# Matrix records of a chunk: 128 consecutive rows loaded by SyncE and a one-hot product in place of a gather by GpSimd

**Trace summary.** The page is one execution under the profiler, slowest core; times in us unless marked ns, Lnnn a source line. Parts: engine busy times, 40 slices in busy tenths (PEclk is TensorE's granted clock), DMA queues, the critical chain, the costliest instruction groups (busy, mean ns, idle before and its releaser), DMA issues.

```text
span 8238.9 us, 134814 instructions
## 1 busy us (share of the span) xinstructions
PE 5535.6 (67%) x42197; PEld 4085.8 (50%) x42197; DVE 4558.3 (55%) x10086; ACT 1856.6 (23%) x5994; POOL 4978.1 (60%) x5265
## 2 busy tenths in 40 slices
PE   3666766666755555555553677768767877787777
PEld 3656665666635554545553222223245655555555
DVE  5888888888846666766662100000035555555555
ACT  2333333333331111111110000000023333333333
POOL 1777777777727777777777111101137777777776
PEclk6666566666575666666655899999966566666666
DMA  6444444444453333333331899999932222222222
GB/s 194 91 90 90 91 91 89 91 91 93 89 166 68 69 68 69 71 70 68 69 67 26 362 426 404 426 426 408 426 130 82 82 81 82 81 82 81 83 81 69
DMA packets 793838, 1178.90 MB, mean 143 GB/s; under 512 B 618927, under 2 KB 646992, under 8 KB 765806
## 3 DMA queue, kind: packets, MB, share of 16 engines
q1 hardware_dynamic: 615242, 914.73, 33.7%
q0 software_dynamic: 172528, 250.30, 13.5%
q10 hardware_dynamic: 5684, 9.22, 0.4%
HBM read 922.11 MB, written 258.33 MB: 143 GB/s over the span
## 4 chain that ended last, share of the span: by engine, by line
POOL 48%; issue 20%; DMA 16%; PE 10%; DVE 3%; ACT 1%; ACTq 0%; POOLq 0%; DVEq 0%; SPq 0%
POOL arena L505 48%; DMA arena<-B_d 12%; PE ps L982 4%; DMA arena<-tab,idx 2%; PE ps L935 2%; PE ps L922 1%; PE ps L894 1%; PE ps L1009 1%; POOL arena L514 1%; DMA tab<-arena 1%; DMA emb_d<-pair 1%; PE ps L1044 0%; PE ps L1016 0%; DVE pair L1257 0%; PE ps L1033 0%
## 5 line engine op out<-in xcount | busy, mean ns | idle before, releaser
L505 POOL DMA_INDIRECT arena<-tab,idx x4992 | 4730.3, 948 | 1803.4 <-issue 1641.1
L935 PE MATMUL ps<-arena 128*128 128x64 f32 x6656 | 1280.4, 372 | 1168.2 <-DMA arena<-tab,idx 1143.5
L935 PEld LDWEIGHTS ps<-arena 128*128 128x128 f32 x6656 | 1219.6, 283 | 1255.4 <-issue 1010.9
L922 PE MATMUL ps<-arena 128*64 128x98 f32 x15872 | 1315.7, 343 | 490.5 <-ACT arena L700 298.8
L922 PEld LDWEIGHTS ps<-arena 128*64 128x64 f32 x15872 | 1123.3, 202 | 624.6 <-issue 388.3
L982 PE MATMUL ps<-arena,ev 128*64 128x512 f32 (+1 forms) x4836 | 1101.1, 602 | 365.5 <-DMA arena<-B_d 276.8
L542 POOL DMA_INDIRECT ev<-emb_d,dvI x186 | 175.1, 942 | 1248.1 <-PE ps L982 1028.2
L982 PEld LDWEIGHTS ps<-arena,ev 128*64 128x64 f32 x4836 | 390.8, 143 | 1075.5 <-issue 735.2
L1243 DVE TENSOR_TENSOR arena<-relT,ps 128x1024 f32<-128x1024 f32 x624 | 758.8, 1216 | 112.8 <-issue 109.8
L1352 DVE COPY pair<-ps 128x512 f32<-128x512 f32 x9 | 5.7, 684 | 1426.5 <-PE ps L982 1426.5
L1286 DVE TENSOR_TENSOR arena<-arena,ps 128x784 f32<-128x784 f32 x784 | 754.7, 963 | 0.0
(11 more groups left out here) (224 smaller groups left out, 4404.0 us busy)
## 6 DMA issues: line engine op xcount, KB each, us to landing
arena<-B_d SPq DMA_DIRECT2D x186, 3136.0 KB, 24.8
B_d<-arena SPq DMA_DIRECT2D x248, 784.0 KB
arena<-tab,idx POOLq DMA_INDIRECT x4992
arena<-rel_d SPq DMA_DIRECT2D x208, 256.0 KB
tab<-arena SPq DMA_DIRECT2D x26, 1024.0 KB, 3.9
attr_s<-arena SPq DMA_DIRECT2D x13, 512.0 KB, 3.0
arena<-attr_s SPq DMA_DIRECT2D x208, 32.0 KB
emb_d<-pair ACTq DMA_DIRECT2D x3, 1664.0 KB, 15.6
```

The costliest lines, as they stand in the source:

```text
L505: pool.indirect_dma_start(gat[:, r, k * width:(k + 1) * width], None, table, bass.IndirectOffsetOnAxis(ap=idx[:, r, k:k + 1], axis=0)).the ...
L922: ins = pe.matmul(ps[3 + j % 2][a * KP:(a + 1) * KP, i2 * KC:(i2 + 1) * KC], Lw[:, j % 2, t, :], Rc[:, j % 2, t, :], start=True, stop=True)
L935: ins = pe.matmul(ps[6 + r % 2][:, k * D:(k + 1) * D], S[:, r % 2, k, :], gat[:, r, k * D:(k + 1) * D], start=True, stop=True)
```

**Old kernel.**

- median of the runs: 8243.32 us
- the profiled execution: 8240.63 us
- its span, first to last instruction: 8238.9 us
- mean granted clock of TensorE: 0.682 of 2.4 GHz
- POOL busy: 4978.1 us (60%)
- DVE busy: 4558.3 us (55%)
- PE busy: 5535.6 us (67%), at the profile's modelled ends
- ACT busy: 1856.6 us (23%)
- DMA queue of SP, hardware: 914.73 MB, 33.7% of 16 engines' span
- DMA queue of POOL, software: 250.30 MB, 13.5%

**Reference program.**

```
L0:  segment_sum(h[src] @ W_msg + b_msg, dst) + h @ W_self + b_self, then divided by its length per node
L1:  segment_sum over edges of (h[src] @ W_rel[edge_type]), 16 relations
L2:  three hops emb = segment_sum(edge_weight * emb[src], dst); mean of h and the three
L3:  per edge a three-layer MLP of (x_source[src], x_target[dst], edge_attr) gives e >= 0;
     segment_sum(e * x_source[src], dst) + x_target
```

**Patch.** SP loads 128 consecutive rows of `rec2_d` per chunk, from the tile t0 in which the chunk's first pair lies (`t0R`, loaded into a register). A record now has three more numbers than fields: the first and the last pair of its tile and d0. VectorE turns the first two into a one-hot `rec_oh` (record by pair); TensorE multiplies d0 by it to get the pairs' nodes and, after VectorE has noted these, the four fields by it, which leaves columns by pair as the transposes did; ScalarE copies four fields instead of three, and VectorE compares and weights the copy. Destinations are kept relative to d0, which takes one more step of VectorE over all records in the set-up. GpSimd's record gathers go away. The steps stand behind positions 3, 5, 7, 9 and 12 of the chunk before.

```
-    RW2 = 4 * P + 1
+    RW2 = 4 * P + 3
...
+            def matrix_rows(c):
+
+                wait(sp, s_["recT"], c)
+                sp.reg_load([t0_reg], t0R[0:1, bass.ds(c, 1)])
+                t0 = sp.snap(t0_reg, min_val=0, max_val=STEPS - P)
+                sp.dma_start(recs, rec2_d[bass.ds(t0, P), :]).then_inc(s_["recs_in"], 16)
+
+            sp.wait_ge(s_["rec2_out"], 16)
+            sp.wait_ge(s_["tix_ok"], 1)
+            matrix_rows(0)
+
             def matrix_out(n):
 
                 def quarters(c):
+                    matrix_rows(c + 1)
                     for r in range(R):
...
-            def matrix_rows(c, b):
-
-                pool.wait_ge(s_["tix_ok"], c + 1)
-                wait(pool, s_["recT"], c - 1)
...
-                pool.indirect_dma_start(recb[:, b, :], None, rec2_d,
-                                        bass.IndirectOffsetOnAxis(ap=tcol2[:, b:b + 1], axis=0)).then_inc(rec_g[b], 16)
...
                         rows_of_group(n, i, r, table, D)
-                        ahead = next_chunk(parts[r], 2)
-                        if ahead:
-                            matrix_rows(*ahead)
...
-            matrix_rows(0, 0)
...
-                act.copy(cols[:, h, :], ps[1][:, 0:3 * P]).then_inc(s_["cols_ok"], 1)
+                act.copy(cols[:, h, :], ps[1][:]).then_inc(s_["cols_ok"], 1)
...
-            def record_columns(c, h):
-
-                pe.wait_ge(s_["wm_ok"], c + 1)
+            def record_nodes(c):
+
+                pe.wait_ge(s_["oh_ok"], c + 1)
                 wait(pe, s_["cols_ok"], c)
-                for f in range(3):
-                    g0 = (0, 1, 3)[f] * P
-                    ins = pe.transpose(ps[1][:, f * P:(f + 1) * P], recb[:, h, g0:g0 + P], ident[:])
+                pe.matmul(ps[1][:, 0:1], rec_oh, recs[:, 4 * P + 2:4 * P + 3], start=True, stop=True).then_inc(s_["q_ps"], 1)
+
+            def record_columns(c):
+
+                pe.wait_ge(s_["q_ok"], c + 1)
+                for f in range(4):
+                    ins = pe.matmul(ps[1][:, f * P:(f + 1) * P], recs[:, f * P:(f + 1) * P], rec_oh, start=True, stop=True)
                 ins.then_inc(s_["recT"], 1)
...
+                        ahead = next_chunk(parts[r], 5)
+                        if ahead:
+                            record_nodes(ahead[0])
                         ahead = next_chunk(parts[r], 9)
                         if ahead:
-                            record_columns(*ahead)
+                            record_columns(ahead[0])
...
-            dve.tensor_tensor(rec2f[:, :, 4 * P], df[:, :, 0], start2[:], ALU.subtract)
+            dve.tensor_copy(rec2f[:, :, 4 * P], start2[:])
+            dve.tensor_tensor(rec2f[:, :, 4 * P + 1], start2[:], cnt2[:], ALU.add)
+            chain(dve.tensor_tensor(rec2f[:, :, 4 * P + 2], df[:, :, 0], start2[:], ALU.subtract))
+            per_tile = rec2f[:, :, 4 * P + 2:4 * P + 3].to_broadcast([P, NC, P])
+            dve.tensor_tensor(dstv, dstv, per_tile, ALU.subtract)
...
+            def record_ends(c):
+
+                dve.wait_ge(s_["recs_in"], c * 16 + 16)
+                dve.tensor_scalar(ends[:], recs[:, 4 * P:4 * P + 2], c128[:, bass.ds(c, 1)], None, ALU.subtract).then_inc(s_["row_d"], 1)
+                dve.wait_ge(s_["row_d"], c * 4 + 1)
+                dve.tensor_scalar(begun_oh, iotaN[:], ends[:, 0:1], None, ALU.is_ge).then_inc(s_["row_d"], 1)
+                dve.wait_ge(s_["row_d"], c * 4 + 2)
+                dve.scalar_tensor_tensor(rec_oh, iotaN[:], ends[:, 1:2], begun_oh, ALU.is_lt, ALU.mult).then_inc(s_["oh_ok"], 1)
+
+            def record_nodes(c):
+
+                dve.wait_ge(s_["q_ps"], c + 1)
+                dve.tensor_tensor(dcolAll[:, bass.ds(c, 1)], ps[1][:, 0:1], stepV[:, bass.ds(c, 1)], ALU.add).then_inc(s_["q_ok"], 1)
+
             def record_weights(c, h):
 
-                dve.wait_ge(rec_g[h], (c + (2 - h)) * 8)
...
+                dve.wait_ge(s_["cols_ok"], c + 1)
+                d2, w = cols[:, h, 2 * P:3 * P], cols[:, h, 3 * P:4 * P]
+                dve.scalar_tensor_tensor(d2, d2, c128[:, bass.ds(c, 1)], iotaN[:], ALU.subtract, ALU.is_equal).then_inc(s_["row_d"], 1)
+                dve.wait_ge(s_["row_d"], c * 4 + 3)
+                dve.tensor_tensor(d2, d2, w, ALU.mult).then_inc(s_["row_d"], 1)
...
-                        ahead = next_chunk(parts[r], 6)
+                        ahead = next_chunk(parts[r], 3)
+                        if ahead:
+                            record_ends(ahead[0])
+                        ahead = next_chunk(parts[r], 7)
+                        if ahead:
+                            record_nodes(ahead[0])
+                        ahead = next_chunk(parts[r], 12)
                         if ahead:
                             record_weights(*ahead)
```

More of the change, by code:

```diff
@@ L134, in gnn_kernel @@
         h2 = sb("h2", [P, 2, G * D // 2])
-        pc_flat = part(max(2 * STEPS, 2 * G * (KP + KC) + 6 * P))
+        pc_flat = part(max(2 * STEPS, 2 * G * (KP + KC) + 8 * P))
         t3_words = 3 * NB * D // 2
@@ L142, in gnn_kernel @@
         Rc = pc_flat[:, 2 * G * KP:2 * G * (KP + KC)].rearrange("p (h s k) -> p h s k", h=2, s=G)
-        cols = pc_flat[:, 2 * G * (KP + KC):2 * G * (KP + KC) + 6 * P].rearrange("p (h f) -> p h f", h=2)
+        cols = pc_flat[:, 2 * G * (KP + KC):2 * G * (KP + KC) + 8 * P].rearrange("p (h f) -> p h f", h=2)
         Bb = arena[:].rearrange("p (u w) -> p u w", u=BUFS)
         stg = part(2 * QS * G // 2 * KC).rearrange("p (h x) -> p h x", h=2)
-        recb = part(2 * RW2).rearrange("p (h j) -> p h j", h=2)
+        zero_flat = part(EA * P)
+        recs = part(RW2)
+        begun_oh = part(P)
+        rec_oh = part(P)
         HS = part(2 * BG * DA).rearrange("p (h f) -> p h f", h=2)
@@ L156, in gnn_kernel @@
         low2 = stg_flat[:, R * G * P // 2 + G * D:R * G * P // 2 + G * D + G * D // 2]
-        tcolAll = sb("tcolAll", [P, KP], I32)
-        tcol2 = sb("tcol2", [P, 2], I32)
+        t0R = sb("t0R", [1, KP], I32)
+        c128 = sb("c128", [P, NCH])
+        ends = sb("ends", [P, 2])
         dcolAll = sb("dcolAll", [P, NCH])
-        dcur = sb("dcur", [P, 1])
         dvI = sb("dvI", [P, NCH], I32)
@@ L242, in gnn_kernel @@
         gather_ok = [sem(f"gather_ok{r}") for r in range(R)]
-        rec_g = [sem(f"rec_g{h}") for h in range(2)]
         b_out = [sem(f"b_out{h}") for h in range(2)]
@@ L270, in gnn_kernel @@
         EREST = (E - TF * P) * EA
-        assert 0 < EREST and STEPS - TF - 1 <= P and P * EA <= 2 * RW2
+        assert 0 < EREST and STEPS - TF - 1 <= P
         RC, RJ = REST // P, REST % P
@@ L950, in _ @@
             pe.wait_ge(s_["proj_mv"], NJ * BG)
-            pe.wait_ge(s_["tix_ok"], 2)
+            pe.wait_ge(s_["tix_ok"], 1)
             def columns(c, h):
@@ L963, in _ @@
             pe.wait_ge(s_["iota_ok"], 1)
-            record_columns(0, 0)
+            record_nodes(0)
+            record_columns(0)
             segment(0)
@@ L1223, in _ @@
             dve.wait_ge(s_["tile_ps"], 1)
-            chain(dve.tensor_copy(tcolAll[:], ps[5][:, 0:KP]))
-            chain(dve.tensor_copy(tcol2[:], tcolAll[:, 0:2]))
-            dve.sem_inc(s_["tix_ok"], 2)
+            dve.tensor_scalar(t0R[:], ps[5][0:1, 0:KP], float(STEPS - P), None, ALU.min).then_inc(s_["tix_ok"], 1)
             dve.wait_ge(s_["rec2_out"], 16)
@@ L1275, in matrix_part @@
                 if j == 0:
-                    dve.wait_ge(s_["cols_ok"], c + 1)
+                    dve.wait_ge(s_["row_d"], c * 4 + 4)
                 u = c * SUBS + j
@@ L1309, in message_pass @@
                 dve.wait_ge(s_["acc_ok"], (n + 1) * NG * G)
+            record_ends(0)
+            record_nodes(0)
             record_weights(0, 0)
```

14 lines of the change are left out of this document (4 added, 10 removed).

**Forecast.** GpSimd's gather issue, one per 1.25 us, was taken as the bound: -76 + 8.5 (start) + 2 (later end of pass one) + 2 (port) = -63.5 us from 8243.3, forecast 8180; range 8164 to 8215.

**Outcome.** The kernel now needs 0.61% less time.

The changed kernel took 8195.8 us (median of four, 8186.1 to 8198.5) against 8243.8 for the kernel before beside it: a ratio of 0.9939, 95% interval 0.9921 to 0.9956, or 48 us less. Timed a second time it took 8188.9 (five runs, 8183.3 to 8191.7), 52 us less, ratio 0.9937 (0.9923 to 0.9950). The forecast was 63.5 less. So the change makes the kernel faster. The prediction's range reached from 8164 up into the loop's case, 8215. 8195.8 lies inside it, but 2 us outside the forecast's own band (8164 to 8194) and in that of the first rival (8195 to 8235); 8188.9 lies in the forecast's. The total alone doesn't tell the two apart.

What follows compares the result with a forecast made beforehand.

Steps and rivals of the forecast that it cites:

- the loop's case: First of the rivals: VectorE-TensorE loop becomes the bound of pass one; 8195 to 8235, say 8205; chance 0.17.
- the forecast's own band: Total time if the forecast holds: 8164 to 8194 us, chance 0.66.
- Slots of GpSimd, 61 x 1.25 = 76 us: Record gathers leaving GpSimd's queue save 1.25 us each: 49 in pass one, 27 in pass two.
- The chain at the start, +8.5: Chunk 0's new chain before GpSimd's first gather delays it 8.5 us, uncovered; bounds 5 and 13.
- The additions in the loop, 4.3 us per chunk: Pass one: added VectorE, TensorE and ScalarE steps and two VectorE waits, about 4.3 us per chunk if none overlap.
- the node wait: Pass one: VectorE waits for TensorE's one-column product where positions 5 and 7 share a group, 0.7 us per chunk.
- The record load's wait, 0.5 per chunk: Pass one: VectorE waits for SyncE's record load behind the write of 784 KB, 0.5 us per chunk.
- The room, 4.5 to 6.9: Pass one: loop's slack under GpSimd's pace per chunk, 6.9 us by group pace, 4.5 by TensorE's wait.
- So GpSimd still sets the pace: Pass one: GpSimd remains the bound, not by much; 2 us charged for a later end, between 0 and 8.7.
- Port: VectorE steps slow gathers beside them: 2 us charged, 0 to 40; rival whole-instruction lock, 8285 at worst, chance 0.04.
- transfers: Rival: the transfers, not their issue, pace the gathers, and the change only gives GpSimd idle time; 8252, chance 0.04.
- set-up: One more 128x1664 VectorE step, 2.0 us, hidden by the first table write; costs 2 us if not.

Runs made afterwards that it cites:

- the two loops: Kernel before and changed kernel, each gathering six steps a group instead of eight in pass one, so GpSimd waits for the loop: 8023.4 and 8174.3 us.
- the edits: Changed kernel, six gathers a group in pass one: node step behind position 8 instead of 7, 8120.4 us; or record steps ahead of their group's last part, 8053.5.
- the loads covered: Changed kernel, six gathers a group in pass one, record_ends and record_weights ahead of their group's last matrix part: 8053.5 us.
- the loop with both edits: Changed kernel, six gathers a group in pass one, node step at 8, all record steps ahead of their group's last part: 7960.1 us, pass one 1881.5.
- the first execution: Profiled execution of the unedited changed kernel from its first timing: 8198.5 us, the slowest of its four.
- the second: Profiled execution of the unedited changed kernel from its second timing: 8183.3 us, the fastest of its five.
- the loop of before: Kernel before with six gathers a group instead of eight in pass one: 8023.4 us, pass one 1924.1, 9.25 a group.
- the loop with six gathers: Changed kernel with six gathers a group instead of eight in pass one: 8174.3 us, pass one 2094.7, 10.07 a group.
- the early load: Changed kernel, eight gathers, with chunk 0's record load issued ahead of the columns of the 13 blocks: 8182.5 us, ratio 0.9926 against before.
- an edited loop: Changed kernel, eight gathers, with the node step behind position 8 (8174.2 us) or the record steps ahead of their group's last part (8172.2).

**Why the prediction was right, and where not.**

- *Slots of GpSimd, 61 x 1.25 = 76 us.* Right: 49.1 and 27.5 us in the kernel with only the gathers left out, and 2077 us for either pass in every kernel where GpSimd sets the pace.
- *The chain at the start, +8.5.* 9.0. The record load was issued at 175.86, not 174.94: 0.99 behind the last weight transfer instead of 0.60. It was used 2.70 later, not 2.2; products and copy took what they were given or less.
- *The additions in the loop, 4.3 us per chunk.* 4.4 measured (170.6/39), but made of other things, so that the sum came out right by luck. By VectorE's account of the two loops: 1.2 for its own steps (forecast 1.0), 1.0 for the node wait (0.7), 0.4 for waits for TensorE, whose new products had been put at 2.0, next to nothing for the record load (0.5), and 1.7 for the register loads ahead of the accumulation, for which I had no term. What the edits gave back is more than these waits: 1.5 for the node wait (57/39) and 3.2 for the register loads (123/39), for VectorE then also waited less for TensorE (101.7 us, 60.6 with the loads covered), and of the two groups of short steps only record_ends is new. The gap behind record_weights stood in the kernel before already, 34.0 us there; so the loop with both edits, which has neither gap, is 43 us faster than that of before (at a clock of 0.73 against 0.67, so part of the 43 may be TensorE's). VectorE's waits of the kernel before had the row that told the price, one gap of 0.87 us in each of the 39 chunks, behind record_weights:

```profile
DVE pair L1257 <- issue: 33.9, 39, 1.0
```

- *The record load's wait, 0.5 per chunk.* 14.7 us in 16 times, 0.4 per chunk, in the first execution, and 7.1 in 4 in the second (200 to 2200 us).
- *The room, 4.5 to 6.9.* 4.3 by the loop of before. The upper figure took the pace of one group without record steps (8.71 us) for that of the loop, which needs 9.25 on average; the lower one, from TensorE's 210.5 us of waiting, was right within what single runs tell. It left 0.2 us a chunk over additions of 4.3, too little to rest the next step on.
- *"So GpSimd still sets the pace": +2 us for a later end of pass one, at most one group (8.7).* This is the step that failed: 18.5 in the first execution, 10.6 in the second (2110.0 and 2102.1 against 2140.5 - 49 = 2091.5). GpSimd did keep its pace, but for some 5 us in the first execution. The loop is a little slower and ends pass one: its lag grows from 13 or 14 us to some 30, the buffers take that up, and it comes out behind the last gather (27.1 and 24.4 us instead of 14.1). TensorE's wait for gathers fell to a ninth, where a third was forecast. This is the rival of the loop, at its lower end, reached with additions of the forecast size and less room. The total still came within 9 and 16 us of 8180, because slots and start came out as forecast and the overrun was small. Why pass one took 7 to 15 us more than the loop with six gathers (2094.7) was not tried; early in the pass the loop still waits for gathers, 23.4 us up to 700.
- *Port, transfers, set-up.* No lock of a whole instruction: in both passes 155 gathers ran beside a 128x128 step of the records, with a median of 945 ns and a longest of 1052; six took over 1.0 us, where none of the other 3169 took over 0.962. Beyond the mean of the others the 155 took under 1 us in all; 2 were charged. That each slot left out shortens a pass by its 1.25 us speaks against transfers as the pace. The set-up's added step can't be seen: its end moved by +0.6 and -1.4 us, and is 171.2 in the mean of the three kernels here without the step and 170.6 in nine with it.

**What to carry to other kernels.**

Room is not read from one undisturbed group. Take the load off the engine that sets the pace and time the loop behind it: that gave 4.3 per chunk here, and its waits named the additions one by one. Where the loop is slower than the engine ahead of it by under a per cent, buffers hide that for a whole pass: the waits of that engine show next to nothing, and the loss stands at the end of the pass, as lag. Before short steps are put in front of something that begins with a register load, look at what the load will lie beside; its 0.6 us stood in the earlier trace rows.

**What was not expected of the hardware.**

- A register load of 0.6 to 0.7 us, with the register work behind it, cost VectorE nothing beside two steps of 0.96 and 0.68 us, and about 0.9 us behind one of 0.3. Two such places per chunk, one of them there before the change, were 94 us of idle time in pass one, and moving both was worth 123 us to the loop.
- The changed kernel and the one with the early load, whose loop runs behind, scatter more: 12.4, 8.4 and 18.1 us between their runs, against 5.7, 4.2 and 7.4 for those with an edited loop. TensorE's clock in 400 us windows of pass one doesn't set them apart (0.63 to 0.68 against 0.60 to 0.70); the cause wasn't tried.
